# A transformer layer: feed-forward weights prepared inside attention, and a new beginning

## The chip, the cores and the metric

One NeuronCore of a Trainium2 chip runs the whole program. The metric is the device time of one execution in microseconds. TensorE (PE) multiplies matrices into the banks of PSUM; VectorE (DVE) and ScalarE (ACT) work on tiles; GpSimd (POOL) is a fourth engine that cannot read PSUM; SyncE (SP) issues the transfers. Each engine runs its instructions in the order in which they are written, and waits on semaphores.

## The reference

x is 2 x 1024 tokens of 512 (2048 rows, 16 tiles of 128), 32 heads of 16. All of it is fp32.

```python
def attn(x, w_q, w_k, w_v, w_o):
    q, k, v = proj(w_q), proj(w_k), proj(w_v)
    attn = softmax(einsum('bhqd,bhkd->bhqk', q, k) / 4, -1)
    return einsum('bse,oe->bso', merge(einsum('bhqk,bhkd->bhqd', attn, v)), w_o)

def bitlinear(x, w, scale):
    w_mean = mean(abs(w))
    return einsum('...i,oi->...o', x, clip(round(w / (w_mean + 1e-5)), -1, 1) * w_mean * scale)

def ffn(x, w_gate, w_up, w_down, s_gate, s_up, s_down):
    xq = int4_quant(x)
    gate = square(relu(bitlinear(xq, w_gate, s_gate)))      # 512 -> 1376
    return bitlinear(int8_quant(bitlinear(xq, w_up, s_up) * gate), w_down, s_down)

x = x + attn(layernorm(x), ...)
x = x + ffn(layernorm(x), ...)
```

What matters here is `bitlinear`: before a weight can be used, the mean of all its absolute values is needed, then each value becomes -1, 0 or 1.

## The kernel before

The program is written by hand engine by engine, with semaphores; the order of the code is the order on each engine. It has three stages.

**Beginning (0 to 146 us).** x is loaded in four groups of four tiles, normalised by VectorE (`dve_bn`, `dve_stats`, `dve_normalise`; GpSimd computes the reciprocal deviations of four tiles at a time in `rstds`), transposed by TensorE (`pe_tile_transpose`) and split into two fp16 parts by ScalarE and VectorE (`act_tile_copy`, `dve_tile_rest`). The weights of q, k and v are scaled and split too (`act_weights`, `dve_weights`). A *job* (`pe_job`, 12 matmuls) makes half of q or k for eight heads; six run ahead. Each is copied by ScalarE, split by GpSimd (`pool_split_job`), written to DRAM (`sp_parts_out`) and read back stacked (`sp_stack_k`, `sp_stack_q`) as the tensor `QK`. Then, for 16 tiles, four pieces of the value projection (three matmuls each, `pe_tile_values`) alternate with one score *item* each (`pe_scores`). The gate and up weights are loaded early into `XV` and `QK`, their absolute values summed by ScalarE (`act_abs`), their means made by TensorE and VectorE (`pe_mean`, `dve_factor`), and they are rounded and clipped by ScalarE and VectorE (`act_round`, `dve_ternary`) between the other work of this stage.

**Attention (146 to 843 us).** Eight super-units of four units of eight steps; a unit is four heads by 512 queries, a step 128 keys. Scores are computed twice. First as items, 32 a unit and two units ahead: VectorE takes the maximum of each (`dve_max`, line 978); three PSUM banks hold items. The maxima are split by GpSimd (`pool_split_max`), turned into rows by TensorE (`pe_max_rows`), copied by ScalarE (`act_rows`) and sent into `QK` as two more rows. Then transposed, with these rows (`pe_scoresT`, line 443; three banks), exponentiated by ScalarE (`act_exp`, line 726) and multiplied with the values (`pe_av`, line 466). A step holds four items, four transposed scores, four exponentials and the value matmuls of two steps earlier, whose sums also give the denominators. Later jobs run in pieces between them. Two heads of a pair lie in rows 0 to 49 and 64 to 113 of the array, its two *sides*. In the last super-unit the down weights are loaded (`sp_down_loads`, ahead of `wo` and of the denominators of batch 0 on the queue), summed by ScalarE at steps 12 to 18, and rounded and clipped by VectorE at steps 23 to 29; at step 8 VectorE inverts those denominators (`dve_reciprocal`).

**Tail (843 to 1082 us).** Output projection, second norm and the feed-forward part, tile by tile.

Of the kernel before, what the change touches and what calls it, by code (L numbers as in the profile page):

```python
# [15 lines left out]
P = 128  # L16
# [19 lines left out]
EARLY_TRANSPOSES = {8: 8, 10: 12}  # L36
# [10 lines left out]
MEAN_BANK = (3, 3, 7)  # L47
# [8 lines left out]
GATE_ORDER = (3, 2, 0, 1)  # L56
# [10 lines left out]
def build(nc, x, wqT, wkT, wvT, woT, wgT, wuT, wdT, s_gate, s_up, s_down, out):  # L67
    ctx = ExitStack()
    with ctx:
# [48 lines left out]
        wsum = sb("wsum", [P, 3, 4], F32)  # L118
        wtot = sb("wtot", [P, 3], F32)
        wmean = sb("wmean", [P, 3], F32)  # L120
        wrec = sb("wrec", [P, 3], F32)
        wfac = sb("wfac", [P, 3], F32)
# [11 lines left out]
        def xin(t):  # L134

            return XV[:, 3, t % 4 * HID:(t % 4 + 1) * HID] if 4 <= t < 8 else PB[:, 0, t % 4]

        xnr = PB[:, 1]
        raw_g = [QK[:, 1].rearrange("p q h t -> p (q h t)").bitcast(F32)[:, 0:INTER],
                 QK[:, 1].rearrange("p q h t -> p (q h t)").bitcast(F32)[:, INTER:2 * INTER],  # L140
                 XV[:, 2, WCOL - 4096:WCOL - 4096 + INTER], XV[:, 3, 2048:2048 + INTER]]
        raw_u = XV[:, 1:3, :].rearrange("p a n -> p (a n)")[:, 0:WCOL]
# [3 lines left out]

        def raw(w, q):

            if w == 0:
                return raw_g[q]  # L150
            if w == 1:
                return raw_u[:, q * INTER:(q + 1) * INTER]
            return XV[:, (0, 3)[q // 2], (q % 2) * DQ:(q % 2 + 1) * DQ]

        def ternq(w, q):
            n = (WCOL, WCOL, DCOL)[w] // 4
            return tern[w][:, q * n:(q + 1) * n]
# [31 lines left out]
        x_in = [sem(f"x_in{r}") for r in range(8)]  # L189
        s_in, wo_in = sem("s_in"), sem("wo_in")  # L190
        raw_in = [sem(f"raw_in{w}") for w in range(3)]
# [4 lines left out]
        w_abs, w_tot, w_psum, w_fac, w_step = sem("w_abs"), sem("w_tot"), sem("w_psum"), sem("w_fac"), sem("w_step")  # L196
        w_round, w_min, w_tern = ([sem(f"{name}{w}") for w in range(3)] for name in ("w_round", "w_min", "w_tern"))
# [54 lines left out]
        def item_of(k):  # L252
# [21 lines left out]
        def tile_bank(t):  # L274
            return t % 4 if t < BT else 6 + t % 2

        def pe_tile_transpose(pe, t):

            pe.wait_ge(xn_ready, t + 1)
            back = 4 if t < BT else 2  # L280
            if t == BT:
                pe.wait_ge(job_copy, JOBS_AHEAD)
            elif t >= back:
                pe.wait_ge(xt_copy, t - back + 1)
# [1268 lines left out]
```

## Time and profile before

| | |
|---|---|
| median of 3 runs | 1085.66 us (1085.1 to 1087.31) |
| profiled execution | 1084.36 us |
| its span, first to last instruction | 1082.5 us |
| PE / DVE / ACT / POOL busy | 961.8 / 872.6 / 767.0 / 144.0 us |
| mean granted clock of TensorE | 0.941 |

Read it by stages: the busy shares are means over three stages with different limits. Idle time of an engine counts only where another waits for it. A granted clock of 1.00 is 2.4 GHz and 0.50 is 1.2 GHz.

### The profile page before, as it was taken

The numbers are of one execution on the slowest core, as the hardware profiler recorded it, in microseconds if no ns is written. First come the engines' busy times: TensorE is split into PE (matmuls) and PEld (weight loads), VectorE is DVE, ScalarE is ACT, GpSimd is POOL, SyncE is SP. The second block draws the span as 40 slices with busy tenths as digits, with TensorE's granted clock in tenths as the row PEclk, the third lists the DMA queues.
The fourth block names the chain that finished last, engine by engine and source line by source line (L and its number), as shares of the span: only waits on it lengthen the run. The fifth ranks groups of instructions, "written<-read, shape, count | busy, mean of one in ns | idle before, by whom it ended". The sixth has DMA issues, their size and how long they took to land.

```text
span 1082.5 us, 17902 instructions
## 1 busy us (share of the span) xinstructions
PE 961.8 (89%) x6231; PEld 321.6 (30%) x6246; DVE 872.6 (81%) x1573; ACT 767.0 (71%) x1436; POOL 144.0 (13%) x284
## 2 busy tenths in 40 slices
PE   4478999999999999999999999997799769888896
PEld 3212322222222222222222222222111335444453
DVE  6188679999999999999999999997721368788874
ACT  5344258888888888888888888886765236666664
POOL 3400000210110110110111111100000111221110
PEclk9879989999999999999999999999855889999998
DMA  9610002112112102102102102104230421111100
GB/s 350 192 57 1 1 1 64 36 36 69 36 31 68 41 28 62 50 21 70 50 21 64 56 21 61 50 20 159 93 88 10 145 70 42 46 44 43 41 30 29
DMA packets 37990, 64.87 MB, mean 60 GB/s; under 512 B 3606, under 2 KB 18966, under 8 KB 37654
## 3 DMA queue, kind: packets, MB, share of 16 engines
q1 hardware_dynamic: 37910, 63.85, 20.1%
q8 instruction: 45, 0.74, 0.3%
q14 instruction: 35, 0.29, 0.1%
HBM read 42.27 MB, written 21.23 MB: 59 GB/s over the span
## 4 chain that ended last, share of the span: by engine, by line
PE 48%; DVE 33%; issue 7%; ACT 5%; DMA 4%; POOL 2%; SPq 1%; DVEq 0%; POOLq 0%; ACTq 0%
DVE mx L978 23%; PE ps L466 17%; PE ps L384 12%; PE ps L443 9%; PE ps L304 5%; PE ps L547 2%; DVE hm L1061 2%; ACT PB L726 1%; POOL rstd L1267 1%; DMA QK<-rden_d 1%; PE ps L569 1%; DVE bst L1009 1%; DVE PB L1007 1%; DMA qk<-att_d 1%; ACT XV L779 1%
## 5 line engine op out<-in xcount | busy, mean ns | idle before, releaser
L978 DVE TENSOR_REDUCE mx<-ps 128x1 f32<-128x512 f32 x1024 | 638.4, 683 | 41.1 <-PE ps L384 38.8
L726 ACT ACTIVATE PB<-ps 128x512 f32<-128x512 f32 x1024 | 535.3, 601 | 104.5 <-PE ps L443 103.4
L384 PE MATMUL ps<-QK 48*128 48x512 f16 x1024 | 348.0, 385 | 29.7 <-DVE mx L978 29.2
L443 PE MATMUL ps<-QK 50*128 50x512 f16 x1024 | 324.0, 397 | 7.4 <-ACT PB L726 5.9
L466 PE MATMUL ps<-PB,Vg 128*32 128x512 f32 x2048 | 288.8, 638 | 0.0
L384 PEld LDWEIGHTS ps<-QK 48*128 48x128 f16 x1024 | 91.6, 94 | 327.3 <-DVE mx L978 234.2
L360 PE MATMUL ps<-XV,wqk 64*128 64x512 f16 x624 | 160.9, 377 | 0.0
L443 PEld LDWEIGHTS ps<-QK 50*128 50x128 f16 x1024 | 76.3, 94 | 128.8 <-ACT PB L726 101.3
L1203 POOL TENSOR_SCALAR nmb<-nm 128x16 f16<-128x16 f32 x32 | 6.6, 205 | 504.8 <-DVE nm L983 504.8
L547 PE MATMUL ps<-tu,Vg 128*128 128x344 bf16 x256 | 49.1, 315 | 25.8 <-DVE XV L1050 25.8
L525 PE MATMUL ps<-wo,XV 128*128 128x512 f32 x128 | 61.0, 621 | 5.9 <-DVE PB L1007 5.2
L466 PEld LDWEIGHTS ps<-PB,Vg 128*32 128x32 f32 x2048 | 41.5, 110 | 72.0 <-issue 45.7
L779 ACT ACTIVATE XV<-ps,agu 128x344 f32<-128x344 f32 x64 | 35.0, 546 | 35.7 <-DVE XV L1050 26.5
L360 PEld LDWEIGHTS ps<-XV,wqk 64*128 64x128 f16 x624 | 59.0, 95 | 1.6
L304 PE MATMUL ps<-PB,XV 128*128 128x512 f16 x192 | 56.8, 408 | 1.5 <-ACT XV L661 1.5
L1050 DVE TENSOR_TENSOR XV<-ps,XV 128x344 f32<-128x344 f32 x64 | 31.6, 510 | 27.2 <-ACT XV L782 24.3
L547 PE MATMUL ps<-tg,Vg 128*128 128x344 bf16 x256 | 48.4, 312 | 2.4 <-ACT Vg L770 1.4
L671 ACT ACTIVATE XV<-ps,vback 128x512 f32<-128x512 f32 x16 | 11.0, 687 | 48.4 <-PE ps L304 48.4
L569 PE MATMUL ps<-td,PB 128*128 128x512 bf16 (+1 forms) x161 | 40.7, 403 | 3.7 <-ACT PB L798 3.0
L1007 DVE TENSOR_TENSOR PB<-ps,PB 128x512 f32<-128x512 f32 x16 | 11.0, 690 | 35.2 <-DMA PB<-x 35.2
L1191 POOL TENSOR_TENSOR spl<-qk,spl 128x512 f16<-128x512 f32 x32 | 37.0, 1155 | 5.9 <-POOL spl L1181 5.7
L547 PEld LDWEIGHTS ps<-tu,Vg 128*128 128x128 bf16 x256 | 24.1, 99 | 42.4 <-DVE XV L1050 31.0
(134 smaller groups left out, 721.5 us busy)
## 6 DMA issues: line engine op xcount, KB each, us to landing
parts_d<-spl SPq DMA_DIRECT2D x64, 128.0 KB
att_d<-OS SPq DMA_DIRECT2D x32, 256.0 KB
PB<-x SPq DMA_DIRECT2D x28, 256.0 KB, 3.5
QK<-parts_d SPq DMA_DIRECT2D x48, 128.0 KB, 2.5
QK<-parts_d SPq DMA_DIRECT2D x16, 256.0 KB, 4.3
XV<-att_d SPq DMA_DIRECT2D x2, 2048.0 KB, 8.3
QK<-rden_d SPq DMA_DIRECT2D x8, 512.0 KB, 7.9
out<-PB SPq DMA_DIRECT2D x16, 256.0 KB, 2.0
```

The lines of the kernel that those rows point to most:

```text
L304: last = nc.tensor.matmul(ps[:, 4 + t % 2, :], xparts[t // BT][:, a, k, t % BT * P:(t % BT + 1) * P], wv[:, b, k, :], start=(k == 0 and m ...
L360: last = nc.tensor.matmul(ps[:, job_bank(n), :], wqk[rows, qk, a, k, group * P:(group + 1) * P], xparts[sup // SPB][rows, b, k, half * HAL ...
L384: nc.tensor.matmul(ps[:, at % S_BANKS, :], QK[rows, sup % 2, 2 * set_ + p, 0, half * HALF + qt * P:half * HALF + (qt + 1) * P], QK[rows, s ...
L443: nc.tensor.matmul(ps[:, T_BANK + t_slot(n) % T_BANKS, :], QK[rows, sup % 2, 2 * set_ + p, 1, kt * P:(kt + 1) * P], QK[rows, sup % 2, 2 * ...
L466: last = nc.tensor.matmul(ps[32 * h:32 * h + 32, av_bank(at), :], Vg[:, set_, kt, h, :], PB[:, (sup * STEPS + step) % 3, h, :], start=(kt ...
L525: last = nc.tensor.matmul(ps[:, 0, :], att[:, r % 2, g, :], wo[:, g, :], start=(g == 0), stop=(g == SPB - 1))
L547: last = nc.tensor.matmul(ps[:, bank + c % 2, 0:CH], xqT[:, r % 2, k, :], w[:, k, c * CH:(c + 1) * CH], start=(k == 0), stop=(k == KT - 1))
L569: last = nc.tensor.matmul(ps[:, 7, :], qiT[0:n, r % 2, k, :], td[0:n, k, :], start=(k == 0), stop=(k == IT - 1))
L726: nc.scalar.activation(PB[:, at % 3, 2 * (i // 2) + t_side(step, i), :], ps[:, T_BANK + t_slot(n) % T_BANKS, :], ACT.Exp, scale=exp_reg).t ...
L779: nc.scalar.activation(rel[:, c % 2, :], ps[:, 2 + c % 2, 0:CH], ACT.Relu, scale=agu[:, r % 2, 0:1]).then_inc(rel_ready, 1)
L978: nc.vector.tensor_reduce(mx[:, v % 2, idx, kh:kh + 1], ps[:, at % S_BANKS, :], AX.X, ALU.max).then_inc(s_used, 1)
L1191: nc.gpsimd.tensor_tensor(spl[:, s, 1, :], qk32[:, s, :], spl[:, s, 0, :], ALU.subtract).then_inc(job_split, 1)
```

## The change

**Beginning.** All 16 tiles of x have a place of their own and are asked for before anything that waits; gate and up are not loaded there. Tiles 8 to 11 are transposed between jobs 3 and 4, tiles 12 to 15 one at a time before the values of tiles 2, 4, 6 and 8. Six value matmuls and two score items alternate in place of three and one, and the items of the first two units are ordered so that the two of a pair lie on different sides. GpSimd computes the deviations of tiles 8 to 11 after the first job split and those of tiles 12 to 15 after the fourth.

**Feed-forward weights.** Their preparation leaves the beginning and VectorE. The raw weights are loaded into `td`, `tu` and `XV`, a half at a time. ScalarE sums the absolute values of gate in units 1 and 2, up in 10 and 11, down in 14 and 15: one half quarter (688 or 704 columns) after steps 2, 3, 6 and 7 of each, 24 passes. In units 3, 12 and 16 GpSimd adds the partial sums, TensorE makes the mean beside the max rows, and ScalarE copies it ahead of them. In units 4, 13 and 17 GpSimd computes the factor and turns the four quarters into -1, 0, 1 with three passes each.

```diff
-EARLY_TRANSPOSES = {8: 8, 10: 12}
+LATE_TRANSPOSES = {2: 12, 4: 13, 6: 14, 8: 15}
+EARLY_UNITS = 2
-GATE_ORDER = (3, 2, 0, 1)
+ABS_UNITS = ((1, 2), (10, 11), (14, 15))
+ABS_HALVES = ((0, 1), (0, 1), (1, 0))
+MEAN_UNITS = (3, 12, 16)
+ABS_STEPS = (2, 3, 6, 7)
...
+        td32 = td[:, :, :].rearrange("p k n -> p (k n)").bitcast(F32)
+        tu32 = tu[:, :, :].rearrange("p k n -> p (k n)").bitcast(F32)
+        raw_home = ((td32, tu32), (td32, XV[:, 0, :]), (XV[:, 0, :], XV[:, 3, :]))
...
+            if v < EARLY_UNITS:
+                return k // 8, k // 4 % 2, k % 2, k // 2 % 2
...
+            for t in range(BT, 12):
+                pe_tile_transpose(pe, t)
+            for n in range(4, JOBS_AHEAD):
+                for m in range(3 * KT):
+                    pe_job(pe, n, m)
...
             for t in range(TILES):
-                if t in EARLY_TRANSPOSES:
-                    for n in range(4):
-                        pe_tile_transpose(pe, EARLY_TRANSPOSES[t] + n)
+                if t in LATE_TRANSPOSES:
+                    pe_tile_transpose(pe, LATE_TRANSPOSES[t])
                 for k in range(KT):
                     pe_tile_values(pe, t, k)
-                    item = items(1)
...
+                    if k % 2:
+                        for item in range(t * 4 + k - 1, t * 4 + k + 1):
+                            pe_scores(pe, 0, item // UNIT_ITEMS, item % UNIT_ITEMS)
...
+        def act_mean(act, w):
+            act.wait_ge(w_psum, w + 1)
+            nc.scalar.activation(wmean[:, w:w + 1], ps[:, rows_bank(MEAN_UNITS[w] + 1), HALF - 1:HALF], ACT.Copy,
+                                 scale=1.0 / (INTER * HID)).then_inc(w_mean, 1)
...
-                if last and step in (12, 14, 16, 18):
-                    act_abs(act, 2, (step - 12) // 2)
+                for w in range(3):
+                    if at in ABS_UNITS[w] and r in ABS_STEPS:
+                        n = ABS_STEPS.index(r)
+                        act_abs(act, w, 2 * ABS_HALVES[w][ABS_UNITS[w].index(at)] + n // 2, n % 2)
...
-                if last and step == 22:
-                    dve_total(dve, 2)
-                    dve_factor(dve, 2)
-                if last and step in (23, 25, 27, 29):
-                    dve_round(dve, 2, (step - 23) // 2)
-                    dve_ternary(dve, 2, (step - 23) // 2, (step - 23) // 2)
...
+        def pool_ternary(pool, w, q):
+
+            own_wait(pool, w_step, 4 * w + 4)
+            nc.gpsimd.tensor_scalar(raw(w, q), raw(w, q), wrec[:, w:w + 1], MAGIC, ALU.mult, ALU.add).then_inc(w_round[w], 1)
+            own_wait(pool, w_round[w], q + 1)
+            nc.gpsimd.tensor_scalar(raw(w, q), raw(w, q), MAGIC + 1.0, MAGIC - 1.0, ALU.min, ALU.max).then_inc(w_min[w], 1)
+            own_wait(pool, w_min[w], q + 1)
+            nc.gpsimd.tensor_scalar(ternq(w, q), raw(w, q), -MAGIC, 1.0, ALU.add, ALU.mult).then_inc(w_tern[w], 1)
...
+                if at in MEAN_UNITS:
+                    pool_mean(pool, MEAN_UNITS.index(at))
+                if at - 1 in MEAN_UNITS:
+                    w = MEAN_UNITS.index(at - 1)
+                    pool_factor(pool, w)
+                    for q in range(4):
+                        pool_ternary(pool, w, q)
...
-            for job in range(1, JOBS_AHEAD):
-                pool_split_job(pool, job)
-            rstds(2)
+            pool_split_job(pool, 1)
+            pool_split_job(pool, 2)
+            pool_split_job(pool, 3)
             rstds(3)
+            pool_split_job(pool, 4)
+            pool_split_job(pool, 5)
...
+                if at == 8:
+                    sp.wait_ge(w_tern[0], 4)
+                    sp_raw_in(sp, 1, 0)
+                if at == 10:
+                    sp.wait_ge(job_psum, 4 * SPB)
+                    sp_raw_in(sp, 1, 1)
+                if at == 13:
+                    sp.wait_ge(vg_ready, 2 * SPB)
+                    sp_down_loads(sp, 1)
+                if at == 14:
+                    sp.wait_ge(w_tern[1], 4)
+                    sp_down_loads(sp, 0)
```

On TensorE, after the first four jobs (`wqk` with `XV`); `PB` with `XV` are value matmuls, `QK` scores, `ident` transposes. Before:

```order
L615 MATMUL ps<-srow,ones 128x3
L340 MATMUL ps<-XV,wqk 128x512 x24
L316 MATMUL ps<-wtot,ones 128x1
L304 MATMUL ps<-PB,XV 128x512 x3
L384 MATMUL ps<-QK 128x512
L304 MATMUL ps<-PB,XV 128x512 x3
L384 MATMUL ps<-QK 128x512
```

And now:

```order
L615 MATMUL ps<-srow,ones 128x3
L292 MATMUL ps<-ident,PB 128x128 x16
L344 MATMUL ps<-XV,wqk 128x512 x24
L312 MATMUL ps<-PB,XV 128x512 x6
L388 MATMUL ps<-QK 128x512 x2
```

Four tiles of transposes moved ahead of the last two jobs, the mean left, and the groups doubled.

On GpSimd, from the first job split on (`spl`; `rstd` is the deviations of four tiles, `rnorm` the norm of the value weights). Before:

```order
L1181 TENSOR_SCALAR spl<-qk 128x512
L1191 TENSOR_TENSOR spl<-qk,spl 128x512
L1285 TENSOR_SCALAR vpe<-bag 128x4
L1287 TENSOR_TENSOR rstd<-vpe,expo 128x4
L1285 TENSOR_SCALAR vpe<-bag 128x4
L1287 TENSOR_TENSOR rstd<-vpe,expo 128x4
L1219 COPY Vg<-XV 128x32x16
```

And now:

```order
L1111 TENSOR_SCALAR spl<-qk 128x512
L1121 TENSOR_TENSOR spl<-qk,spl 128x512
L1251 TENSOR_SCALAR vpe<-bag 128x4
L1253 TENSOR_TENSOR rstd<-vpe,expo 128x4
L1268 TENSOR_TENSOR rnorm<-sqtot,expo 128x1
L1111 TENSOR_SCALAR spl<-qk 128x512
L1121 TENSOR_TENSOR spl<-qk,spl 128x512
```

Before, the last of six splits stands there, with both sets of deviations behind it; now the first split, with the deviations of tiles 8 to 11 right behind.

On ScalarE, in unit 1 from its second step on (`qk` is a job's copy, `OS` the sums, `PB` exponentials, `nmT` the max rows). Before:

```order
L679 ACTIVATE qk<-ps 128x512
L726 ACTIVATE PB<-ps 128x512 x2
L732 ACTIVATE OS<-ps 128x512
L726 ACTIVATE PB<-ps 128x512 x12
L737 ACTIVATE nmT<-ps 8x512
L726 ACTIVATE PB<-ps 128x512 x18
```

And now:

```order
L671 ACTIVATE qk<-ps 128x512
L713 ACTIVATE PB<-ps 128x512 x2
L719 ACTIVATE OS<-ps 128x512
L713 ACTIVATE PB<-ps 128x512 x4
L696 ACTIVATE tg,wsum<-td 128x688
L713 ACTIVATE PB<-ps 128x512 x4
L696 ACTIVATE tg,wsum<-td 128x688
L713 ACTIVATE PB<-ps 128x512 x4
L724 ACTIVATE nmT<-ps 8x512
L713 ACTIVATE PB<-ps 128x512 x8
L696 ACTIVATE tg,wsum<-td 128x688
L713 ACTIVATE PB<-ps 128x512 x4
```

Abs passes stand behind the exponentials of four steps.

## Rows read from the trace of the kernel before

**Rows 1.** Stages: us, busy PE, PEld, DVE, ACT, POOL; PEclk, DMA share, GB/s.

```profile
146.00:728.00 582.00, 563.36 (x4306) 156.69 (x4304) 558.66 (x924) 501.15 (x977) 77.39 (x178) 0.99 0.17 44
...
786.00:843.00 57.00, 53.39 (x194) 7.89 (x190) 9.98 (x18) 31.88 (x62) 2.49 (x2) 0.50 0.18 46
843.00:1082.50 239.50, 193.31 (x1041) 105.99 (x1056) 169.69 (x385) 132.10 (x241) 36.47 (x46) 0.95 0.18 55
```

**Rows 2.** Timeline of the beginning: start us, us, engine, line, operation, count [idle before].

```profile
34.77 5.35 PE L340 MATMUL ps<-XV,wqk 128*128 128x512 f16 x24
...
45.06 1.72 SPq L1341 DMA_DIRECT2D QK<-parts_d  x4
...
50.56 0.62 POOL L1181 TENSOR_SCALAR spl<-qk 128x512 f16<-128x512 f32 x1 [3.38 <-DMA parts_d<-spl]
...
52.98 1.02 POOL L1287 TENSOR_TENSOR rstd<-vpe,expo 128x4 f32<-128x4 f32 x1 [0.18 <-POOL vpe L1285]
54.09 1.91 DVE L884 TENSOR_SCALAR PB<-PB,bag,rstd 128x512 f32<-128x512 f32 x4 [18.31 <-issue]
...
60.40 0.60 PE L384 MATMUL ps<-QK 48*128 48x512 f16 x1
```

**Rows 3.** Timeline of TensorE between the first and last early score.

```profile
88.00 0.82 PE L304 MATMUL ps<-PB,XV 128*128 128x512 f16 x3
...
88.76 0.39 PE L384 MATMUL ps<-QK 48*128 48x512 f16 x1
...
89.08 0.82 PE L304 MATMUL ps<-PB,XV 128*128 128x512 f16 x3
...
100.02 1.10 PE L287 MATMUL ps<-ident,PB 128*128 128x128 f32 x8
...
144.81 0.39 PE L384 MATMUL ps<-QK 48*128 48x512 f16 x2
```

**Rows 4.** Timeline of TensorE in a step of attention, scores of both kinds.

```profile
722.75 0.39 PE L384 MATMUL ps<-QK 48*128 48x512 f16 x1
722.75 0.60 PE L443 MATMUL ps<-QK 50*128 50x512 f16 x2
```

**Rows 5.** Timeline of ScalarE in unit 10, and in the unit with abs.

```profile
363.38 2.06 ACT L726 ACTIVATE PB<-ps 128x512 f32<-128x512 f32 x4 [0.26 <-PE ps L443]
365.87 2.06 ACT L726 ACTIVATE PB<-ps 128x512 f32<-128x512 f32 x4 [0.42 <-PE ps L443]
...
774.91 2.06 ACT L726 ACTIVATE PB<-ps 128x512 f32<-128x512 f32 x4 [0.40 <-PE ps L443]
776.84 1.40 ACT L706 ACTIVATE td<-XV 128x1408 bf16<-128x1408 f32 x1
...
778.20 2.08 ACT L726 ACTIVATE PB<-ps 128x512 f32<-128x512 f32 x4
```

**Rows 6.** Groups of GpSimd by form: count, busy us, mean ns, idle before.

```profile
L1181 POOL TENSOR_SCALAR spl<-qk 128x512 f16<-128x512 f32 x32 | 19.9, 621 | 88.1 <-ACT qk L679 75.6 <-DMA parts_d<-spl 12.6
...
L1261 POOL TENSOR_TENSOR XV<-XV,QK 128x512 f32 x12 | 16.0, 1332 | 0.1
...
L1203 POOL TENSOR_SCALAR nmb<-nm 128x16 f16<-128x16 f32 x32 | 6.6, 205 | 504.8 <-DVE nm L983 504.8
```

**Rows 7.** Timeline of VectorE: ends of the last units with scores, and the reciprocal.

```profile
728.18 0.19 DVE L983 TENSOR_REDUCE nm<-mx 128x16 f32<-128x32 f32 x1
...
748.89 0.19 DVE L983 TENSOR_REDUCE nm<-mx 128x16 f32<-128x32 f32 x1
...
757.68 1.75 DVE L1001 RECIPROCAL qk<-qk 128x256 f32<-128x256 f32 x1 [6.21 <-DMA qk<-att_d]
...
780.05 0.19 DVE L983 TENSOR_REDUCE nm<-mx 128x16 f32<-128x32 f32 x1
```

**Rows 8.** Timeline of TensorE: value matmuls of two steps of unit 30.

```profile
788.59 1.93 PE L466 MATMUL ps<-PB,Vg 128*32 128x512 f32 x8
...
792.28 1.93 PE L466 MATMUL ps<-PB,Vg 128*32 128x512 f32 x8
```

More of the change, by code:

```diff
@@ L311, in pe_mean @@
             pe.wait_ge(w_tot, w + 1)
-            if w == 0:
-                pe.wait_ge(wn_tot, 3)
-            elif w == 1:
-                pe.wait_ge(w_fac, 1)
-            nc.tensor.matmul(ps[:, MEAN_BANK[w], 8 * w:8 * w + 1], ones[:], wtot[:, w:w + 1], start=True, stop=True)\
-                .then_inc(w_psum, 1)
+            nc.tensor.matmul(ps[:, rows_bank(MEAN_UNITS[w] + 1), HALF - 1:HALF], ones[:], wtot[:, w:w + 1],
+                             start=True, stop=True).then_inc(w_psum, 1)
         def pe_norm(pe, w):
@@ L368, in pe_scores @@
         def pe_scores(pe, sup, unit, k):
-            qt, p, side, kh = item_of(k)
+            qt, p, side, kh = item_of(sup * 4 + unit, k)
             set_, half = unit // 2, unit % 2
@@ L411, in t_slot_wait @@
                 pe.wait_ge(rows_used, min(unit + 2, UNITS))
+                if unit in MEAN_UNITS:
+                    pe.wait_ge(w_mean, MEAN_UNITS.index(unit) + 1)
             else:
@@ L605, in _ @@
                 pe_tile_transpose(pe, t)
-            for n in range(JOBS_AHEAD):
+            for n in range(4):
                 for m in range(3 * KT):
@@ L953, in dve_tile_rest @@
                                            in1=high, op0=ALU.mult, op1=ALU.subtract).then_inc(xl_ready, 1)
-        def dve_round(dve, w, q):
-            if q == 0:
-                dve.wait_ge(w_fac, w + 1)
-            dve.wait_ge(w_abs, 4 * w + q + 1)
-            nc.vector.tensor_scalar(raw(w, q), raw(w, q), wrec[:, w:w + 1], MAGIC, ALU.mult, ALU.add).then_inc(w_round[w], 1)
-        def dve_ternary(dve, w, q, order):
-            dve.wait_ge(w_round[w], order + 1)
-            nc.vector.tensor_scalar(ternq(w, q), raw(w, q), MAGIC, 1.0, ALU.subtract, ALU.min).then_inc(w_min[w], 1)
-            dve.wait_ge(w_min[w], order + 1)
-            nc.vector.tensor_scalar(ternq(w, q), ternq(w, q), -1.0, None, ALU.max).then_inc(w_tern[w], 1)
         def dve_max(dve, sup, unit, k):
-            qt, p, side, kh = item_of(k)
+            qt, p, side, kh = item_of(sup * 4 + unit, k)
             idx = qt * 4 + side * 2 + p
@@ L991, in dve_superunit @@
                     dve_reciprocal(dve, 0)
-                if last and step == 22:
-                    dve_total(dve, 2)
-                    dve_factor(dve, 2)
-                if last and step in (23, 25, 27, 29):
-                    dve_round(dve, 2, (step - 23) // 2)
-                    dve_ternary(dve, 2, (step - 23) // 2, (step - 23) // 2)
         def dve_reciprocal(dve, b):
@@ L1126, in _ @@
             dve_v_back(dve)
-            dve_tiles(dve, 2)
+            for t in range(8, 12):
+                dve_normalise(dve, t)
             dve_weights(dve, 2, 0, HID, 3)
@@ L1278, in _ @@
             g.memset(magic[:], MAGIC).then_inc(consts, 1)
+            g.memset(minus[:], -1.0).then_inc(consts, 1)
             pool.wait_ge(consts, 1)
@@ L1423, in sp_tail_loads @@
         def sp_tail_loads(sp):
-            sp.wait_ge(job_split, 4 * SUPERS)
-            sp.wait_ge(vg_ready, 2 * SUPERS)
-            sp_down_loads(sp)
+            for w in range(3):
+                sp.wait_ge(w_tern[w], 4)
             for g in range(SPB):
@@ L1490, in _ @@
             sp_parts_out(sp, 5)
[L1491 to L1493 removed]
+            sp.wait_ge(w_low, 5)
+            sp_raw_in(sp, 0, 0)
+            sp_raw_in(sp, 0, 1)
             sp_max_rows(sp, 0)
```

255 lines of the change are left out of this document (102 added, 153 removed).

## The prediction

> **What bounds the kernel now.** I read the stage table first [rows 1], then the beginning in order of time [rows 2, 3], attention on TensorE and ScalarE [rows 4, 5], the groups of GpSimd [rows 6], and the last two stages [rows 7, 8]. From 146 to 728 us VectorE is busy 558.66 of 582 us: 28 units of 20.71 us (728.18 to 748.89, [rows 7]), each 32 maxima back to back. There only VectorE and the loop of TensorE and ScalarE around it count; GpSimd is busy 77 us and free. The beginning is not bound by an engine. TensorE ends its sixth job at 34.77 + 5.35 = 40.1 us and the first score runs at 60.40 [rows 2]. VectorE sits 18.3 us before it normalises tile 8, since GpSimd computes that tile's deviations only at 52.98, behind six job splits, one of which waits 3.38 us for a transfer. From 60.40 to 144.81 TensorE paces: 64 groups of three value matmuls and a score, 1.08 us each when nothing is in the way (88.00 to 89.08, [rows 3]), 63 turns of 68 us, so some 16 us are disturbances (transposes, slow clock, VectorE late with the feed-forward weights). Near the end a unit takes 31.16 us in place of 20.71, with a wait of 6.21 us for a transfer in it [rows 7]. The last two units run at half clock, 0.50 [rows 1], 3.69 us a step [rows 8]. The stage after 843 us (239.5 us) is left as it is.
>
> **The start.** All of x is asked for ahead of the splits, the deviations of tiles 8 to 11 follow the first split, and gate and up (5.6 MB) are not loaded there. So the 18.3 us go. What is late next: TensorE gets four tiles of transposes ahead of jobs 4 and 5; 1.10 us for two tiles [rows 3] makes 2.2, so the first values start at 40.1 + 2.2 = 42.3 and the first score could follow at 43.6. But the score also needs its stacked Q, which was requested at 45.06 behind the parts of job 2 [rows 2], on a loaded queue. With the load gone and split 2 still behind two others I take 46 us; VectorE's second normalisation, behind the deviations of tiles 12 to 15, frees it at about the same time. Bounds 43.6 (nothing in the way) and 50 (as now). Gain 60.4 - 46 = 14.4 us, between 10 and 17.
>
> From the first score to the last pair: a group is now six values and two scores. In the trace three values occupy 88.00 to 88.76 and the score 88.76 to 89.08 [rows 3], that is 0.76 and 0.32; three more values add 0.67, as 24 job matmuls of the same width take 5.35 us, 0.22 each [rows 2]. The second score is of the other side of the array; a score and a transposed score of opposite sides start together at 722.75 [rows 4], so it rides along. A group is 0.76 + 0.67 + 0.32 = 1.75 us; without overlap it would be 0.22 more. VectorE needs at most 2 x 20.71/32 = 1.3 us for two maxima, so it keeps up and hides the remainders of the late tiles that stand between. 31 groups: 54.3 us. To that four single tiles of transposes (0.55 each, with their turns 2.6), and by estimate the max rows (0.3), a stop at the last weight split (0.5) and a slow clock after the gap at 43 to 46 (2): 59.7 us in place of 84.4, a gain of 24.7. Bounds: 31 x 0.22 = 6.8 less if the pairs don't overlap, 4 more if none of the disturbances shows. **Start: -39.1 us, between -28 and -46.**
>
> **Abs inside attention.** The 24 half abs passes (4 in each of six units) go behind the fourth exponential of steps 2, 3, 6 and 7. In a unit ScalarE waits 0.42 us before most steps and 0.26 after the step with the sums [rows 5]. The trace has abs passes of 1408 columns: 776.84 to the next exponential at 778.20, 1.36 us; an exponential of 512 columns takes 2.06/4 = 0.515. Between them a half of 688 columns is 0.515 + 176 x 0.94 ns = 0.68 us (estimate; 0.76 if the read of the sum, 0.22 there, is not shortened). The loop first exponential, fourth transposed score, value matmuls, next transposed score has no slack in a step of 2.49 us, so I count what sticks out of the wait: 18 x (0.68 - 0.42) + 6 x (0.68 - 0.26) = 7.2 us. The three means add a small matmul and a small copy ahead of the max rows copy, on which the first exponential of step 5 waits: 0.5 us each, 1.5. **Sum +8.7**, between +2 (the three score banks ahead of VectorE hide most) and +20 (nothing hidden: 24 x 0.76 and 3 x 0.6).
>
> **Ternary on GpSimd.** Twelve passes of 1376 columns a weight. The one row of this form is the cast of 512 columns, 621 ns, against 205 ns for 16 columns [rows 6]: 0.84 ns a column, 1.35 us a pass, with a turn of 0.18 (as before 52.98, [rows 2]) 18.4 us a weight. By estimate they start 8.5 us into units 4, 13 and 17, behind two splits and the factor, and end 6 us into the next. Queued behind them on GpSimd is that unit's split of the maxima (TensorE asks for it in the sixth of eight steps, 12 us in), a job split, and behind that, on the DMA queue, the stacked Q that is due at the unit's end; all are met with 2 to 3 us to spare. In unit 14 ScalarE's first abs pass of the down weights, behind the third step, waits for a memset behind the passes of unit 13: 1 us to spare. So I count 0, with the other end under the rivals. The raw loads (1.4 MB a half) stand behind each unit's other requests, and are needed half a unit or more later: 0.
>
> **The end of attention.** In the unit from 748.89 to 780.05 VectorE waits 6.21 us for the denominators, whose transfer is queued behind 2.8 MB of down weights, runs its reciprocal of 1.75 us, then meets a slow clock and two abs passes [rows 5, 7]: 10.45 us over a plain unit. The down weights are now loaded and done 15 units earlier; only 1 MB of wo stands ahead, so the transfer should land about when it is asked for. The reciprocal stays: **-8.7**, and -4 if the wait is only shortened. In the last two units two abs passes, a mean and the ternary passes go: only about a step's stretch and a 0.5 us matmul lie on TensorE's path, **-1** (0 to -3).
>
> Of the clock: in those two units TensorE is busy 53.39 of 57 us and is granted 0.50, the lower of its two levels (1.2 GHz) [rows 1]; the score matmuls have ended, and that is so in the new kernel too. So I take 3.69 us a step again. The Trainium skill, "TensorE: Matmul & The Clock Gate", Part 1, says that idleness is the throttled state and that activity releases it; by that rule taken plainly these units should not have stayed low in this trace, and they did; it counts as the second rival.
>
> **Sum.** 39.1 gained at the start, 8.7 lost in the middle, 8.7 and 1 gained at the end: -40.1. The profiled execution took 1084.36 us, so 1044.3; the median of the runs is 1.3 above it: **1046 us**.
>
> **Rivals.**
> 1. ScalarE becomes the bound: the abs passes cost all they take and the means 0.6 each, +20 in place of +8.7, 1057 us. For it: the transposed scores wait on ScalarE in every step. Against: the 0.4 us waits are real. 0.10.
> 2. Without abs and ternary passes the clock stays at the higher level in the last two units: 14 steps at 2.49 (363.38 to 365.87, [rows 5]) in place of 3.69, 17 us less, 1029 us. Against: the fall comes with the end of the scores, not with the abs. 0.07.
> 3. The start gains less, since pairs don't overlap or the stacked Q comes as late as now: 1057 us (6.8 and 4). Against: the two matmuls at 722.75. 0.08.
> 4. **Slower:** GpSimd's passes run like its product of two fp32 tiles, 1332 ns for 512 columns [rows 6], 2.20 ns a column, 3.23 us a pass. Each weight then ends 22.6 us later, less 3 to spare: the split of the maxima and the stacked Q of units 5, 14 and 18 stop TensorE, and the first abs of unit 14 stops ScalarE. 3 x 19.6 = 59 us, 1105 us. It decides from a pass of 2.8 us. Against: that row reads two tiles, these passes read one. 0.03. The Trainium skill, "GPSIMD Engine Reference", 4.1 Engine selection, keeps elementwise work on VectorE and calls GpSimd half as fast for two inputs but about line-rate for one; the two rows, 621 and 1332 ns for one and two inputs, agree.
> 5. The beginning is still held by the DMA queue and the feed-forward work merely moves, so that nothing measurable is left: 1085 us. 0.01.
>
> **How the numbers follow.** The forecast (1036 to 1055) has 0.71. A measurement of this kernel can tell about 0.2%, 2.2 us, from no change. Faster: 0.71 + 0.10 + 0.07 + 0.08 = 0.96; same 0.01; slower 0.03. The range takes rival 1 and 3 whole and half the way to the second, since the bounds of the start reach there too: 1030 to 1060, with some 0.15 outside.
>
> **What would show it.** First score near 46 us (now 60.4) and last early pair near 106 (now 144.8). Groups of 1.75 us on TensorE between them. Units of 20.7 us without abs and about 21.9 with. GpSimd passes of 1.3 to 1.4 us. No wait before the reciprocal, and a last unit with scores of about 22.5 us. Steps of 3.69 us at the end. The prediction is wrong if GpSimd's passes reach 2.7 us, if pairs run one after the other, if units with abs take 23 us, or if the clock stays high at the end.

## The result, and the profile of the changed kernel

| | before | changed |
|---|---|---|
| median of 10 executions | 1085.67 us (1084.48 to 1095.03) | 1035.57 us (1017.42 to 1038.33) |
| profiled execution | 1084.36 us, clock 0.941 | 1036.11 us, clock 0.961 |
| ratio | | 0.9415, 95% interval 0.9371 to 0.9459 |

The kernel is faster, by more than the forecast of 1046. The ratio is taken over the shorter executions of both kernels, so it lies below that of the medians, 0.954. The executions spread over 21 us, and by and large the longer one is, the lower its mean granted clock (1017.4 us at 0.984, 1038.2 at 0.958). The kernel before spreads too: 10.6 us here, and 1066.9 to 1095.6 in its executions beside the runs below. The profiled execution is one of the long ones.

By stage, in the profiled executions, from VectorE's last step of a unit (the negated maxima), the end of the last value matmul and the end of the span:

| stage | before | changed | change | forecast |
|---|---|---|---|---|
| start to the end of unit 1's maxima | 146.1 | 107.6 | -38.5 | -39.1 |
| 29 units to the end of unit 30's | 603.0 | 607.9 | +4.9 | +8.7 |
| the unit with the reciprocal | 31.2 | 33.2 | +2.0 | -8.7 |
| from there to the last value matmul | 62.6 | 48.2 | -14.4 | -1 |
| the rest | 239.7 | 237.2 | -2.5 | 0 |

The beginning, from the timeline of the changed kernel (start us, us, engine, line, operation, count, idle before):

```profile
34.38 2.69 DVE L905 SCALAR_TENSOR_TENSOR PB<-wo,wscale,PB 128x2048 f16<-128x2048 f32 x1
...
35.12 2.97 POOL L1121 TENSOR_TENSOR spl<-qk,spl 128x512 f16<-128x512 f32 x1 [0.18 <-ACT qk L671]
...
41.63 1.46 PE L312 MATMUL ps<-PB,XV 128*128 128x512 f16 x6
...
43.64 2.26 SPq L1310 DMA_DIRECT2D QK<-parts_d  x4
...
47.88 0.71 PE L388 MATMUL ps<-QK 48*128 48x512 f16 x2 [4.79 <-issue]
...
53.30 0.39 PE L388 MATMUL ps<-QK 48*128 48x512 f16 x2
53.63 1.47 PE L312 MATMUL ps<-PB,XV 128*128 128x512 f16 x6
...
55.03 0.39 PE L388 MATMUL ps<-QK 48*128 48x512 f16 x2
...
105.70 0.60 PE L388 MATMUL ps<-QK 48*128 48x512 f16 x3
```

Against [rows 2, 3]: the first score runs at 47.88 instead of 60.40, the last early pair at 105.70 instead of 144.81. TensorE stands still for 4.79 us ahead of the first score. The stacked Q was asked for at 43.64, only 1.4 us sooner than before. Ahead of it one split of GpSimd's took 2.97 us (its mean is 1.21) while VectorE worked on 2048 columns beside it; how much of the lateness that explains wasn't tried. Two scores of a pair share one row of 0.39 us, and a group takes 55.03 - 53.30 = 1.73 us.

Attention and its end, from the stage table (stretch, us, busy PE, PEld, DVE, ACT, POOL, clock, DMA share, GB/s):

```profile
107.60:715.50 607.90, 584.90 (x4442) 161.34 (x4441) 578.77 (x959) 533.76 (x1063) 132.35 (x238) 0.99 0.21 54
715.50:721.10 5.60, 3.79 (x26) 0.91 (x27) 5.60 (x9) 3.27 (x7) 0.83 (x4) 1.00 0.04 9
721.10:748.70 27.60, 27.60 (x108) 5.77 (x100) 16.79 (x28) 15.09 (x28) 0.00 (x0) 0.50 0.26 91
748.70:768.90 20.20, 18.91 (x74) 2.74 (x66) 0.08 (x2) 11.19 (x22) 0.83 (x4) 0.50 0.05 14
768.90:797.00 28.10, 22.97 (x148) 5.25 (x146) 0.00 (x0) 23.39 (x47) 2.50 (x2) 1.00 0.34 85
797.00:1034.00 237.00, 190.82 (x1041) 104.52 (x1056) 169.73 (x385) 131.83 (x241) 37.28 (x46) 0.96 0.17 56
```

Where [rows 1] had 0.50 over the whole of the last 57 us of attention, the clock now falls at 721.1, in the middle of the unit with the reciprocal, and is back at 768.9, in the middle of the last two units. What stands at the fall and on either side of the return, from the timelines of VectorE and TensorE:

```profile
715.36 0.19 DVE L929 TENSOR_REDUCE nm<-mx 128x16 f32<-128x32 f32 x1
...
717.85 1.74 DVE L941 RECIPROCAL qk<-qk 128x256 f32<-128x256 f32 x1
...
720.20 0.39 PE L388 MATMUL ps<-QK 48*128 48x512 f16 x1 [1.81 <-DVE mx L924]
...
748.53 0.19 DVE L929 TENSOR_REDUCE nm<-mx 128x16 f32<-128x32 f32 x1
...
751.39 1.93 PE L468 MATMUL ps<-PB,Vg 128*32 128x512 f32 x8
...
755.09 1.93 PE L468 MATMUL ps<-PB,Vg 128*32 128x512 f32 x8
...
772.43 1.07 PE L468 MATMUL ps<-PB,Vg 128*32 128x512 f32 x8
...
774.82 1.07 PE L468 MATMUL ps<-PB,Vg 128*32 128x512 f32 x8
```

The wait of 6.21 us for the denominators [rows 7] is gone. But VectorE runs its reciprocal in one piece, the three score banks stay full, TensorE stands still for 1.81 us, and 0.9 us later its clock is at 1.2 GHz. Steps without scores take 3.70 us at the low clock, as in [rows 8], and 2.39 us at the high one. Steps with scores take 4.53 us there in place of 2.49.

The feed-forward work inside attention, from ScalarE's timeline in the first unit with abs passes:

```profile
137.86 2.06 ACT L713 ACTIVATE PB<-ps 128x512 f32<-128x512 f32 x4
139.77 0.81 ACT L696 ACTIVATE tg<-td 128x688 bf16<-128x688 f32 x1
140.44 0.24 ACT L696 ACTIVATION_READ_ACCUMULATOR tg<-td 128x1 f32 x1
140.53 2.09 ACT L713 ACTIVATE PB<-ps 128x512 f32<-128x512 f32 x4
```

and from GpSimd's groups by form (count, busy us, mean ns, idle before):

```profile
L1172 POOL TENSOR_SCALAR td<-td,wrec 128x1376 f32<-128x1376 f32 x4 | 5.7, 1412 | 0.4 <-POOL wrec L1167 0.4
...
L1174 POOL TENSOR_SCALAR td<-td 128x1376 f32<-128x1376 f32 x4 | 5.3, 1333 | 0.8 <-POOL td L1172 0.8
```

A step with an abs pass takes 140.53 - 137.86 = 2.67 us, 0.18 over a plain one. GpSimd's passes take 1.33 to 1.44 us.

### The profile page after: what moved, and what is told of

Its sections match the earlier page's. It is cut to its first block, busy times and chain, and to the rows that moved or that the text cites. A ratio compares the mean times of both kernels' runs of the same rounds, so it can differ in the third digit from the quotient of the medians.

```text
span 1034.1 us, 17981 instructions
## 1 busy us (share of the span) xinstructions
PE 936.1 (91%) x6231; PEld 318.9 (31%) x6246; DVE 852.0 (82%) x1530; ACT 755.6 (73%) x1455; POOL 200.3 (19%) x339
## 4 chain that ended last, share of the span: by engine, by line
PE 48%; DVE 31%; ACT 9%; issue 7%; DMA 3%; POOL 2%; SPq 1%; DVEq 0%; POOLq 0%; ACTq 0%
DVE mx L924 21%; PE ps L468 17%; PE ps L388 12%; PE ps L447 9%; ACT PB L713 5%; PE ps L312 4%; PE ps L548 2%; DVE hm L1001 2%; POOL rstd L1232 2%; PE ps L344 1%; DVE bst L949 1%; DVE PB L947 1%; DMA QK<-rden_d 1%; ACT XV L770 1%; DMA tu<-wkT 1%
## 5 line engine op out<-in xcount | busy, mean ns | idle before, releaser
L388 PE MATMUL ps<-QK 48*128 48x512 f16 x1024 | 339.8, 390 | 26.2 <-DVE mx L924 21.5
L468 PE MATMUL ps<-PB,Vg 128*32 128x512 f32 x2048 | 283.3, 627 | 0.0
L312 PE MATMUL ps<-PB,XV 128*128 128x512 f16 x192 | 48.4, 389 | 0.0
```

The lines of the kernel that those rows point to most:

```text
L312: last = nc.tensor.matmul(ps[:, 4 + t % 2, :], xparts[t // BT][:, a, k, t % BT * P:(t % BT + 1) * P], wv[:, b, k, :], start=(k == 0 and m ...
L388: nc.tensor.matmul(ps[:, at % S_BANKS, :], QK[rows, sup % 2, 2 * set_ + p, 0, half * HALF + qt * P:half * HALF + (qt + 1) * P], QK[rows, s ...
L468: last = nc.tensor.matmul(ps[32 * h:32 * h + 32, av_bank(at), :], Vg[:, set_, kt, h, :], PB[:, (sup * STEPS + step) % 3, h, :], start=(kt ...
```

## Experiments

Two theories stood at the outset. **A:** a stop of TensorE (here behind the reciprocal; in the kernel before, behind the denominators and the abs passes) lets the clock fall, in some executions and for a varying time. **B**, the prediction's: the clock falls because the scores end. (In the text of e1_again, B is instead that the beginning or the last stage varies.) Times are medians with lowest and highest; "long" means over 1030 us.

**The changed kernel again**, on two other chips: e1_again and e8_same.

> The changed kernel once more, unchanged. Its executions so far lie between 1017.4 and 1038.3 us, and the longer one is, the lower its mean granted clock (0.984 to 0.958). In the profiled execution (1036.1 us) TensorE stands still for 1.81 us while VectorE runs its reciprocal at 717.85, the clock falls at 721.1 and stays at 0.50 until 768.9; steps take 4.53 us there in place of 2.49 with scores and 3.69 in place of 2.39 without. Theory A (the fall behind the reciprocal comes in some executions and lasts for a varying time): an execution of about 1017 has no slow stretch between 715 and 800, and the unit with the reciprocal takes 22 to 23 us. Theory B (the beginning or the last stage is what varies): a short execution still has the slow stretch near 721, and is shorter elsewhere.

> The changed kernel, unchanged, as the measure for the three runs beside it on the same chip. Expected again: times spread from 1017 to 1038 us, the longer the lower the mean granted clock. If this chip lets the clock fall less readily than the first did, all lie near 1017, and what the runs with other stops show has to be read against that.

Measured: 1030.3 (1017.3 to 1038.5) and 1028.8 us (1019.3 to 1037.6), three long ones of six each; with the first ten, 12 of 22. The profile of e8_same (1031.9 us) has two falls:

```profile
717.00:721.90 4.90, 3.08 (x25) 0.63 (x24) 4.90 (x8) 2.57 (x6) 0.43 (x2) 1.00 0.02 3
721.90:742.40 20.50, 20.50 (x79) 4.53 (x76) 11.93 (x19) 11.50 (x22) 0.00 (x0) 0.50 0.21 64
742.40:752.70 10.30, 8.69 (x56) 2.10 (x53) 4.38 (x9) 8.70 (x18) 0.83 (x4) 1.00 0.28 116
752.70:762.90 10.20, 9.69 (x39) 1.65 (x38) 0.00 (x0) 5.61 (x12) 0.00 (x0) 0.50 0.11 27
762.90:791.00 28.10, 23.00 (x148) 5.25 (x146) 0.00 (x0) 23.41 (x46) 2.50 (x2) 1.00 0.35 85
```

The first follows the reciprocal as above; it lasted 20.5 us here, 47.8 in the first profile and in that of e1_again. So in these three what varies is how long the clock stays down behind the same stop. No profile is of an execution near 1017; that the clock held in those is read from their mean, 0.984, alone.

**The stop taken away** (e2_recip_late), **made longer** (e3_recip_twice), **cut up** (e5_recip_cut, and e18_cut_again on another chip).

```diff
 e2:
-                if last and step == 8:
-                    dve_reciprocal(dve, 0)
+            if last:
+                dve_reciprocal(dve, 0)
...
-                        sp_rden_out(sp, 0)
                     if unit == 2:
+                        sp_rden_out(sp, 0)
                         sp_rdn_in(sp, 0)
 e3:
+            if b == 0:
+                nc.vector.reciprocal(den[:, 1, :], den[:, 0, :]).then_inc(den_rec, 1)
+                dve.wait_ge(den_rec, 1)
 e5, e18:
-                if last and step == 8:
-                    dve_reciprocal(dve, 0)
+                if last and 8 <= step < 16:
+                    dve_reciprocal(dve, 0, step - 8)      # 32 of the 256 columns
```

> The reciprocal of the first half of the denominators is moved behind VectorE's last maximum, where VectorE has nothing else to do, and its way out and back on the queue one unit later. Theory A (TensorE's stop of 1.81 us behind the reciprocal lets the clock fall): no stop, so no fall; the unit takes 20.7 us, the last steps 2.39 us, and every execution is at or below the shortest of the changed kernel, about 1015 us, with little spread. Theory B (the clock falls as the scores come to their end, whatever VectorE does): the spread from 1017 to 1038 stays, less the 1.7 us of the reciprocal.

> The same reciprocal is computed twice, first into a spare tile, so that TensorE's stop at that place is about 3.6 us in place of 1.81. Theory A: the clock falls in every execution; all are about as long as the long ones of the changed kernel plus 1.7, near 1038 us. Theory B (the stop has nothing to do with it): the same spread as the changed kernel, 1.7 us later: 1019 to 1040.

> The changed kernel with the reciprocal of the first half of the denominators cut into eight pieces of 32 columns, one behind the maxima of each of eight steps, and the way to and from memory as in the changed kernel. If the stop of 1.81 us at one place lets the clock fall, pieces of some 0.25 us do not, and most executions lie near 1017, the shortest of the changed kernel (VectorE's work is the same or 0.5 us more). If what helped when the reciprocal was moved was the later transfer to memory and back, the spread of the changed kernel stays: 1017 to 1038, half of them above 1028.

> The version with the reciprocal in eight pieces once more, without filler, on the chip of the two runs beside it: 1014 to 1017 us again. With the chance of a fall that the runs e2 and e15 show for kernels without a stop (one execution in five or six), one long execution of about 1035 may be among them.

Measured: e2 1016.2 us (1015.3 to 1035.3), one long of six, beside 1030.3 for e1 on the same chip. e5 1016.1 (1013.6 to 1016.8) and e18 1017.3 (1015.4 to 1019.2), none long. Together one long execution in 18, where the changed kernel has 12 in 22 (one more of e2's, 1022.6 us, has a lower mean clock, 0.978). The end of attention in the profile of e2:

```profile
715.00:735.60 20.60, 19.89 (x132) 5.32 (x129) 19.85 (x34) 17.51 (x35) 0.84 (x4) 1.00 0.30 104
735.60:775.00 39.40, 31.71 (x205) 7.65 (x209) 1.66 (x2) 34.22 (x67) 3.34 (x6) 1.00 0.30 78
```

The unit is a plain one and the last two units run 2.39 us a step throughout. The scores end here as well and the clock does not fall, so the end of the scores doesn't bring the fall by itself, as B has it. e5 leaves the transfers at their place in the queue, so it is the stop and not a later transfer that counts. The e2 profile's span is 21.2 us below e1's (1014.0 and 1035.2): 1.5 us are the stop (a unit with such a stop takes 22.23 in place of 20.71 us in e6), the rest is 47.8 us of low clock, 0.4 us lost for each. e3 went against A as I had put it: 1026.2 us (1020.7 to 1028.4), none long. In its profile the clock fell behind a double stop but was back after 17.0 us. A longer stop does not mean a longer fall.

**The same stop in other places** (e9, e10, e11, and e6, which is the same kernel as e11 on another chip): two reciprocals of a constant, 1.75 us together, of no use, on the kernel of e2.

```diff
+                if last and step == 8:            # e9; e10: sup == 6 and step == 24; e6, e11: sup == 5 and step == 8
+                    for i in range(2):
+                        nc.vector.reciprocal(spare[:, i * P:(i + 1) * P], ones[:])
```

> Reciprocal moved behind the last maximum as in the run e2_recip_late, and two reciprocals of 128 columns of a constant, of no use, put on VectorE in the plain middle of attention (ninth step of unit 20, near 550 us), about 1.8 us together. If a stop of TensorE alone lets the clock fall, there is a stretch at 0.50 behind it in some or all executions; a step takes 4.53 in place of 2.49 us in it, 0.45 us lost for each us of it; times from 1018 to some 1040. If it takes the neighbourhood of the end of the scores, no fall there: 1.8 us over e2_recip_late, 1018 us, with as little spread.

> The reciprocal moved behind the last maximum, and two reciprocals of 128 columns of a constant, of no use, in the place where it stood: a stop of the same length in the same step, without the denominators and their transfers. Theory C: a stop lets the clock fall only where TensorE has no projection jobs left (its last job matmul is at 654 us; from 660 to 680 it runs 130 matmuls where it ran 156 in 20 us before). Then the clock falls here in some executions: 1018 to 1040 us. Theory D: the transfers of the denominators are what it takes: no fall, all within 1017 to 1020.

> The same two idle reciprocals 16 steps earlier, near 675 us, two units before the scores end, where the projection jobs have ended. Theory C: the clock falls here in some executions too, and steps take 4.53 in place of 2.49 us while it lasts: up to 1040 us. Theory E: it takes the end of the scores, some 30 us behind the stop: no fall here, all within 1017 to 1020.

> The same two idle reciprocals near 553 us, where TensorE still has projection jobs, once more and on this chip. Theory C: no fall, all within 1017 to 1020 us, as in the run e6_stop_mid. If times here spread to 1030 and above, the jobs are not what matters, and the earlier result was the chip's.

Measured, with the low clock shown in each profile behind the stop:

| stop near | executions | over 1030 | median (range) | profile |
|---|---|---|---|---|
| 553 us (e6) | 6 | 0 | 1018.6 (1017.0 to 1020.1) | none |
| 553 us (e11) | 6 | 0 | 1018.9 (1017.8 to 1026.4) | none |
| 675 us (e10) | 6 | 0 | 1022.8 (1017.9 to 1025.4) | none |
| 717 us (e9) | 6 | 2 | 1024.7 (1019.1 to 1037.1) | 47.8 us from 722.5 |

So the stop alone does it at 717, without denominators or transfers (theory D falls). At 553 it costs its own 1.5 us in ten of twelve executions; two take 1024.9 and 1026.4 at a lower mean clock. At 675, five of six are 4 to 7 us longer than the sixth, again at a lower clock (0.976 to 0.979), so short falls are likely, but the profile is of the sixth. So longer times are more frequent where TensorE has no projection jobs left, as C says, yet the long ones came only close to the end of the scores; which of the two weighs more is not settled.

**The passes of the kernel before** (e4, e7, e12, e13). e4 cuts them out of the old kernel, e12 leaves them and takes the stop away (the reciprocal behind VectorE's last maximum, its way to memory and back one unit later), e7 puts such passes into e2, e13 into the changed kernel.

```diff
 e4:
+            n = 8 if w == 2 else None
-            nc.scalar.activation(ternq(w, q), raw(w, q), ACT.Abs, accum_out=wsum[:, w, q:q + 1]).then_inc(w_abs, 1)
+            nc.scalar.activation(ternq(w, q)[:, 0:n], raw(w, q)[:, 0:n], ACT.Abs, accum_out=wsum[:, w, q:q + 1]).then_inc(w_abs, 1)
 e7, e13:
+                if last and step in (12, 14, 16, 18):
...
+                    nc.scalar.activation(spare[:], tern[2][:, 0:1376], ACT.Abs).then_inc(spare_done, 1)
 e12:
-                if last and step == 8:
+                if last and step == 15:
                     dve_reciprocal(dve, 0)
```

> The kernel before, with the four abs passes of the down weights in its last units cut from 1408 columns to 8 (this leaves out most of the mean of the down weights). There the clock falls at 784.8, 5 us after the scores end, and stays at 0.50 to the end of attention. Theory A (stops of TensorE let it fall, there those behind abs passes of 1.4 us in a step): the clock holds, 15 steps take 2.39 in place of 3.69 us, about 20 us less: 1066 us. Theory of the prediction (the fall comes with the end of the scores): the clock falls there all the same, only the stretch of the passes goes: 1081 to 1085 us.

> Reciprocal moved behind the last maximum as in the run e2_recip_late, and four abs passes of 1376 columns, of no use, put on ScalarE behind steps 12, 14, 16 and 18 of the last 32, where the kernel before has those of the down weights. If such passes let the clock fall and hold it low there, the last 14 steps take 3.69 in place of 2.39 us in every execution: 18 us and the passes themselves, 1034 to 1040 us. If the fall in the kernel before had another cause, only what sticks out of the passes is added, some 1 us each: 1018 to 1021 us.

> The kernel before with the reciprocal moved behind VectorE's last maximum and its way out and back one unit later; the four abs passes of the down weights stay in the last units. The unit of 31.16 us shrinks to about 22.5 (the wait of 6.21 and the reciprocal go). If the passes alone held the clock low at the end, steps stay 3.69 us there and the kernel takes some 10 us less than before: about 1074. If it takes both, the stop and the passes, the clock holds: another 18 us, about 1057.

> The changed kernel with its reciprocal in place, and four abs passes of 1376 columns, of no use, behind steps 12, 14, 16 and 18 of the last 32, as in the run e7_late_passes. If the stop lets the clock fall and the passes keep it low, as in the kernel before, nearly all executions are long: 1034 to 1042 us. If the passes add nothing to what the stop does, the spread of the changed kernel stays, 2 to 3 us later: 1020 to 1041, some half below 1030.

Measured: e4 1068.7 us (1062.0 to 1078.4) against 1084.0 (1080.6 to 1092.2) for the old kernel beside it; in its profile the last units run 2.39 us a step at 1.00, though three of six lie above 1072 at a lower mean clock. e12 1073.9 (1072.0 to 1079.8), all twelve at 0.938 to 0.947. e7 1018.9 (1017.5 to 1019.9). e13 1042.8 (1019.7 to 1051.7), five of six above 1035. TensorE at the fall in the kernel before, then the last units of e12 and the whole low stretch of e13:

```profile
784.57 0.40 PE L443 MATMUL ps<-QK 50*128 50x512 f16 x1 [1.39 <-ACT PB L726]
```

```profile
755.00:783.70 28.70, 24.16 (x156) 6.23 (x154) 21.83 (x35) 26.32 (x51) 1.66 (x8) 1.00 0.52 170
783.70:838.30 54.60, 51.31 (x187) 7.75 (x187) 9.99 (x18) 30.70 (x59) 2.49 (x2) 0.50 0.21 51
```

```profile
721.00:809.60 88.60, 84.61 (x308) 13.63 (x304) 16.83 (x28) 54.57 (x99) 3.33 (x6) 0.50 0.20 58
```

In the old kernel the passes alone bring the fall, without any stop at the reciprocal: the unit shrank (31.2 to 21.8 us), the 3.69 us a step stayed, and 1074 was what that side foresaw. They are stops too: behind a pass TensorE waits 1.39 us for ScalarE, at 784.57 in the kernel before with the fall at 784.8, and at 781.15 in e12 with the fall at 783.7. With the passes taken out the clock held in the profiled execution (e4). In the changed kernel passes behind the reciprocal keep the clock low to the end of attention, 88.6 us; but the same passes without the stop do nothing (e7), though TensorE waits 1.26 and 1.27 us behind two of them; that goes against a rule by which they suffice. Those passes take 0.12 us less of a step than the old ones, and VectorE has no ternary passes beside them; whether either matters wasn't tried. The mean clock holds the beginning as well: the profiles of e12 and e16 (below) both have a stretch of 41.0 us at 0.50 there, the kernel before one of 20.5.

**Work in the waits** (e16_old_filler, e17_cut_filler): matmuls of no use in each of the last 16 steps, four in the kernel of e12, two in that of e5.

```diff
+                if last and step >= 16:
+                    for i in range(4):            # e17: 2
...
+                        nc.tensor.matmul(ps[:, 0, :], wqk[:, 0, 0, 0, 0:P], wqk[:, 1, 0, 0, :], start=True, stop=True)
```

> The kernel of the run e12_old_recip_late (the old kernel with the reciprocal late, where the clock fell at 783.7 in the profile and every execution was 1072 to 1080 us), with four matmuls of no use (128 rows, 512 columns, fp16, about 0.22 us each at the high clock) in each of the last 16 steps, ahead of the value matmuls. If waits of TensorE within the steps are what lets the clock fall and stay low there, it holds: steps of 2.4 to 2.9 us in place of 3.69, 10 to 18 us less, 1055 to 1064. If the fall has another cause, the four cost 0.43 us each at the low clock, 16 x 1.7 = 27 us more: about 1100.

> The version with the reciprocal in eight pieces (e5_recip_cut) with two such matmuls of no use in each of the last 16 steps. The steps there are 2.39 us with TensorE about 80% busy, so 0.44 us more fit in: the same time as that version, 1014 to 1017 us, and no long execution if waits are what lets the clock fall. If the filler delays the steps instead, up to 16 x 0.44 = 7 us more.

Measured: e16 1069.8 us (1066.5 to 1074.7) in twelve executions, mean clock 0.961 to 0.974 where e12 had 0.938 to 0.947; e17 1025.6 (1023.7 to 1026.4). The same two stretches of e16:

```profile
755.00:783.70 28.70, 25.70 (x164) 6.70 (x162) 21.81 (x34) 25.36 (x49) 1.66 (x8) 1.00 0.54 172
783.70:832.50 48.80, 41.85 (x242) 10.49 (x243) 9.99 (x18) 31.52 (x61) 2.49 (x2) 1.00 0.23 57
```

Where the clock of e12 fell it now holds, with the same passes, and the mean clocks say the same of the other executions. No wait of TensorE in these steps is over 0.67 us, where e12 has 1.39. So the clock holds where TensorE waits less; whether by the work put into the waits or by the longer step, in which the passes hide, the run doesn't separate. The filler isn't hidden. Steps are 3.36 us instead of 2.39, 0.24 for each matmul (2.93 with two, e17): TensorE and ScalarE wait for each other in a ring, so a wait of TensorE there is no free room (with the filler it still waits 0.47 us a step for ScalarE). The gain over e12 (on another chip) is 4 us where I expected 10 to 18.

**Two other terms of the sum** (e14_abs_out, e15_one_side), on the kernel of e5.

```diff
 e14:
+            m = 8
-            nc.scalar.activation(ternq(w, q)[:, part * n:(part + 1) * n], raw(w, q)[:, part * n:(part + 1) * n], ACT.Abs,
+            nc.scalar.activation(ternq(w, q)[:, part * n:part * n + m], raw(w, q)[:, part * n:part * n + m], ACT.Abs,
 e15:
-                return k // 8, k // 4 % 2, k % 2, k // 2 % 2
+                return k // 8, k // 4 % 2, k // 2 % 2, k % 2
```

> The version with the reciprocal in eight pieces (e5_recip_cut, 1016.1 us), with the 24 abs passes cut from 688 columns to 8 (this leaves out most of the three means, and so changes the weights). The prediction put 7.2 us on the passes and 0.5 on each mean; the units of the changed kernel say 4.05 and 1.92: 0.54 to 0.84 us over 20.71 in the six units with passes and 0.63 in the three behind the means. By the units: the six fall to 20.7, the three stay at 21.35, the kernel takes 4 us less, 1012. By the prediction: 7 us less, 1009.

> The version with the reciprocal in eight pieces (e5_recip_cut, 1016.1 us), with the two early scores of a pair taken from the same side of the array instead of opposite sides. If opposite sides are what lets the second score ride along, each of the 32 groups takes 0.22 us more, 1.94 in place of 1.72, and the kernel 6.8 us more: 1023. If something else sets the group (the values, or VectorE's maxima, 1.3 us for two), nothing changes.

Measured: e14 1011.1 us (1009.4 to 1013.3), 5.0 below e5 (which ran on another chip, as for e15); in the traces its 29 units take 602.9 us instead of 608.0. So the passes cost about 5 us (4.8 in the six units that hold them), and the three units behind the means keep 0.39 each. e15 1022.3 (1020.0 to 1043.7), 6.2 above e5. Its early groups, from TensorE's timeline:

```profile
58.97 0.60 PE L388 MATMUL ps<-QK 48*128 48x512 f16 x2
59.51 1.47 PE L312 MATMUL ps<-PB,XV 128*128 128x512 f16 x6
60.91 0.60 PE L388 MATMUL ps<-QK 48*128 48x512 f16 x2
```

60.91 - 58.97 = 1.94 us a group, as worked out: opposite sides make the second score ride along. The execution profiled is its long one:

```profile
723.00:750.40 27.40, 25.03 (x164) 6.70 (x160) 22.07 (x44) 23.15 (x46) 1.67 (x8) 1.00 0.29 100
750.40:801.60 51.20, 47.98 (x173) 6.77 (x176) 0.00 (x0) 29.18 (x57) 2.49 (x2) 0.50 0.22 52
```

There the clock fell behind the scores with neither a reciprocal nor a pass ahead of it; TensorE's longest wait in those steps is 0.67 us. So what B says can happen, in few executions; a longer stop or passes bring the fall more often.

**A version that beats both kernels:** the reciprocal in eight pieces (e5, e18): twelve executions between 1013.6 and 1019.2 us on two chips, where the changed kernel has 1017 to 1038.

## Why the prediction was wrong, step by step

- **The start, -39.1: right in sum.** -38.5. The first score came at 47.88 (46 foreseen, within 43.6 to 50) and the last pair at 105.70 (106). That the sum is so close is luck: the first came 1.9 us late, and from it to the last pair it took 57.8 us in place of 59.7. The stacked Q was indeed next; a group is 1.73 us (1.75), and e15 confirms the 0.22.
- **Abs and means, +8.7: right in kind, too large.** +4.9. The pass takes 0.76 us from its start to the next exponential (139.77 to 140.53), more than my 0.68, yet only 0.18 of it lengthens a step. I took the slack to be the wait of 0.42 behind the end of an exponential. A following instruction starts 1.91 us after the first of four exponentials, not 2.06, so that the slack is 2.49 - 1.91 = 0.58. 24 x 0.18 = 4.3 us; e14 measures about 5 (7.2 foreseen), the means 1.2 (1.5). The stage shows less than their sum since two units that hold neither, its first and its eighth, became 0.6 and 0.3 us shorter.
- **Ternary on GpSimd, 0: right.** 1.33 to 1.44 us a pass (1.35), 18.1 us a weight (201.8 to 219.9; 18.4 foreseen). Rival 4 has no sign.
- **The unit with the reciprocal, -8.7: wrong, +2.0 in the profiled execution.** The wait of 6.21 went as said. But I let "the reciprocal stays" cost 1.75 us, and it stops TensorE for 1.81 us and lets the clock fall, by their times for long in 12 of 22 executions. Cut up (e5), the unit takes 21.1 us, 10.1 less than before.
- **The last two units: the step that failed is "So I take 3.69 us a step again".** I had read the fall in the kernel before as coming with the end of the scores, "and that is so in the new kernel too". e2 and e5 have that end and steps of 2.39 us. What brought it there, by e4 and e12, were the abs passes that the change takes away. Measured -14.4 us in a long execution; with the clock held, 40.1 us from unit 31's maxima to the last value matmul (e2), -22.5. The second rival named this with 0.07 and priced it at 17 us with 2.49 a step. Neither it nor the forecast had that the same kernel can go either way.
- **The rest, 0:** -2.5. It lies between 235.7 and 239.0 us in the profiles of the changed kernel and its variants; I have no cause for it.

Start and middle together left the forecast 3.2 us too high. That the profiled execution lies only 8 us under the forecast is luck again: the unit with the reciprocal took 10.7 us more than foreseen and the last two units 13.4 less, most of both by the clock. In the executions near 1017, where by its mean the clock held, both would come out lower. The Trainium skill, "TensorE: Matmul & The Clock Gate", Part 1, says that idleness is the throttled state and activity releases it. On the way down the runs agree (e16: work in the waits, 1.00 where it was 0.50). On the way up they differ: from 721.10 to 748.70 TensorE's records are busy 27.60 of 27.60 us, and the clock stayed at 0.50. But in the kernel before it had also fallen at 754.1, while TensorE stood still for 8.12 us, and was back at 764.3, with TensorE at work again since 760.03:

```profile
758.00:763.00 5.00, 2.96 (x13) 0.46 (x15) 3.76 (x5) 1.09 (x3) 0.00 (x0) 0.50 0.00 0
763.00:768.00 5.00, 5.00 (x32) 1.14 (x28) 4.25 (x7) 4.47 (x9) 0.00 (x0) 0.87 0.17 36
```

I had used the long low stretch at the end against the rule, and so gave its first half too little weight.

## What to carry to other kernels

When a stretch at the low clock is read from one profile, ask what TensorE waited for just ahead of its fall, and whether the change takes that wait away; what happens to stand at the same time (here the end of the scores) need not be the cause. A long instruction on the engine that paces the loop can cost more than its own time where TensorE has little else to do (here 1.5 us of its own, and up to 20 with the low clock behind it): cut it into pieces behind each step (1.74 us in one piece, 0.34 in each of eight), or move it behind the last turn. And where times spread, list each execution with its mean clock before a stage is explained from one of them.

## What the runs showed of the hardware that I had not expected

The same kernel on the same chip takes between 1017 and 1038 us, with a mean clock of 0.984 to 0.958. In its profiles the clock falls behind one stop of 1.8 us, and a fall behind such a stop or a double one lasts 17.0, 20.5, 47.8 or (with passes behind it) 88.6 us. It can persist while TensorE's records are without a gap (27.60 of 27.60 us), and with a stop twice as long none of six executions was over 1028.4 us. What ends a fall stays open. One GpSimd split beside a VectorE pass of 2048 columns took 2.97 us, where their mean is 1.21.
